# Row maxima for the softmax shift: from element-wise stores through DRAM to a 32x32 transposition and direct transfers

**Profiler page.** How to read it: one execution, slowest core, us unless ns; L and a number is a source line. 1 busy time by engine, 2 the same in 40 slices (tenths; PEclk the granted TensorE clock), 3 DMA queues, 4 the chain that set the end, 5 groups by cost and what they waited for, 6 DMA issues and landing times. The chain is left out here.

```text
span 7409.2 us, 132632 instructions
## 1 busy us (share of the span) xinstructions
PE 6717.0 (91%) x50614; PEld 2534.8 (34%) x50614; DVE 5282.6 (71%) x9650; ACT 4346.4 (59%) x9296; POOL 5441.7 (73%) x5522
## 2 busy tenths in 40 slices
PE   6888989999999999998989998989899887999999
PEld 2233333333333333333333333333333332344443
DVE  6876777777777777777777777777777773466666
ACT  2555656666566666665656665556566555466665
POOL 3777878888888888888878888878888888222222
PEclk8999999999999999999999999999999998899999
DMA  1111111111111111111101111111111100344443
GB/s 29 14 23 23 23 23 23 23 23 22 15 23 23 23 23 23 23 23 23 23 10 23 23 23 23 23 23 23 23 23 23 23 10 16 92 105 107 104 108 93
DMA packets 432600, 248.86 MB, mean 34 GB/s; under 512 B 357097, under 2 KB 415217, under 8 KB 427873
## 3 DMA queue, kind: packets, MB, share of 16 engines
q1 hardware_dynamic: 419680, 214.68, 13.4%
q0 software_dynamic: 12288, 25.71, 1.7%
HBM read 162.70 MB, written 77.59 MB: 32 GB/s over the span
## 5 line engine op out<-in xcount | busy, mean ns | idle before, releaser
L669 ACT ACTIVATE probs<-bank 128x392 f32<-128x392 f32 x6400 | 2813.6, 497 | 2243.5 <-PE bank L722 1830.7
L524 DVE TENSOR_REDUCE part_max<-bank 128x1 f32<-128x448 f32 x5600 | 3190.5, 613 | 753.0 <-PE bank L715 496.9
L435 POOL TENSOR_TENSOR psum<-probs 128x392 f32<-128x392 f32 x2048 | 2085.8, 1018 | 491.8 <-ACT probs L669 448.3
L715 PE MATMUL bank<-ks,qs 96*128 96x448 f16 x5600 | 2080.1, 372 | 366.8 <-DVE part_max L524 321.8
L438 POOL TENSOR_TENSOR psum<-psum,probs 128x392 f32<-128x392 f32 x2048 | 2083.9, 1018 | 381.1 <-ACT probs L669 97.8
L722 PE MATMUL bank<-qs,ks 98*128 98x392 f16 x6400 | 1860.5, 341 | 140.4 <-ACT probs L669 126.8
L731 PE MATMUL bank<-probs,vs 128*32 128x392 f32 x12288 | 1835.0, 524 | 32.3 <-POOL psum L438 18.6
L733 PE MATMUL bank<-psum,ones 128*32 128x392 f32 x4096 | 1807.0, 524 | 0.0
L715 PEld LDWEIGHTS bank<-ks,qs 96*128 96x128 f16 x5600 | 550.7, 98 | 2031.5 <-DVE part_max L524 1408.0
L722 PEld LDWEIGHTS bank<-qs,ks 98*128 98x128 f16 x6400 | 613.6, 100 | 831.0 <-ACT probs L669 331.9
L1042 ACT ACTIVATE h<-l_bank,xin 128x392 f32<-128x392 f32 x1024 | 637.7, 673 | 415.8 <-PE l_bank L1136 415.8
(11 more groups left out here) (147 smaller groups left out, 6114.9 us busy)
## 6 DMA issues: line engine op xcount, KB each, us to landing
xin<-in_x_dram SPq DMA_DIRECT2D x64, 784.0 KB, 9.1
xs<-x_dram SPq DMA_DIRECT2D x512, 98.0 KB, 2.5
xpk<-in_x_dram SPq DMA_DIRECT2D x64, 392.0 KB
t_dram<-t SPq DMA_DIRECT2D x32, 784.0 KB, 4.7
x_dram<-xn SPq DMA_DIRECT2D x32, 784.0 KB, 6.2
res<-t_dram SPq DMA_DIRECT2D x256, 98.0 KB, 2.7
out_dram<-fin POOLq DMA_DIRECT2D x256, 98.0 KB, 2.8
gate_w<-gate_dram SPq DMA_DIRECT2D x64, 98.0 KB, 3.3
```

What stands on the lines that cost most here:

```text
L435: gp.tensor_tensor(into, one, two, ALU.add).then_inc(sum_part, 1)
L524: v.tensor_reduce(part_max[:, b, m:m + 1], m_bank[place.bank()][:, 0:MW], AX.X, ALU.max).then_inc(m_used, 1)
L669: s.activation(probs[:, held(c, k), :], s_bank[n % 3][:, 0:2 * QW], ACT.Exp, scale=scale).then_inc(p_ready, 1)
L715: mm(m_bank[place.bank()][:, 0:MW], qs[par][0:KS, b * P:(b + 1) * P], ks[par][0:KS, m * MW:(m + 1) * MW], start=True, stop=True).then_inc( ...
```

**Old kernel.**

- time, median of 3 runs (lowest to highest): 7406.7 us (7383.8 to 7407.2)
- profiled execution: its own time / span: 7411.0 us / 7409.2 us
- mean granted TensorE clock: 0.959
- TensorE (PE) busy: 6717.0 us, 91%
- VectorE (DVE) busy: 5282.6 us, 71%
- GpSimd (POOL) busy: 5441.7 us, 73%
- ScalarE (ACT) busy: 4346.4 us, 59%
- DMA packets, of them under 512 B: 432600, 357097

**Computes.**

```python
x = x + conv(_gn(x), sign(weight))
t = _to_tokens(x)                                   # 32 x 3136 x 64
# attention on _ln_t(t): Q, K, V with 32 columns each
attn = jnp.einsum('bqu,bku->bqk', Q, K) * scale
w = jax.nn.softmax(attn, axis=-1)
t = t + jnp.einsum('bqk,bku->bqu', w, V) @ W_o + b_o
t = t + ffn(_ln_t(t))                               # 8 experts, softmax gate
```

**Modification.** VectorE writes the four maxima of each query into the first columns of a 128 x 32 tile (whose other columns stay zero) and transposes each of its 32 x 32 squares. ScalarE makes the coarse part in f16 and its multiple in f32, and GpSimd subtracts the two to get the rest. Eight transfers (fewer for the last group of an image), each of up to four pieces of 64 B, go from these tiles straight into `qs`; before it was one store of 2-byte elements to DRAM and one load back. The two small VectorE operations that made the parts are gone. Tiles alternate by `turn`; ScalarE waits for the transfers of two groups earlier.

```diff
-ROW_AFTER = (1.2, 4.1)
+ROW_AFTER = (1.2, 2.2, 3.2, 3.6)
...
-                for n, kind in enumerate(("blockmax", "row")):
+                for n, kind in enumerate(("blockmax", "rowpart", "rowrest", "row")):
                     order.append((place + ROW_AFTER[n], stage, kind, (b // MR,)))
...
+def row_landed(n):
+
+    pieces = 2 * (P // U)
+    last = pieces if S % P == 0 else 2 * (S % P // U)
+    return 16 * (n // NMR + 1) * (last if n % NMR == NMR - 1 else pieces)
...
-        row_max, row_parts = sb("row_max", [P, NMR * MR]), sb("row_parts", [P, 2, NMR, 2, MR], F16)
+        row_max, row_turned, row_whole = sb("row_max", [P, U]), sb("row_turned", [P, 2, U]), sb("row_whole", [P, 2, U])
+        row_parts = sb("row_parts", [P, 2, 2, U], F16)
...
-                        sp.wait_ge(rowmax_ready, im.count(NMR, r + 1))
-                        sp.dma_start(row_dram[par, r, :, 0:size, :].rearrange("t b p -> p t b"), row_parts[:, par, r, :, 0:size],
-                                     allow_slow_non_contiguous=True).then_inc(row_bounced, 16)
-                        sp.wait_ge(row_bounced, im.count(16 * NMR, 16 * r + 16))
-                        sp.dma_start(qs[par][KS:KS + 2, n0:n1], row_dram[par, r].rearrange("t b p -> t (b p)")[:, 0:n1 - n0]).then_inc(row_ready[r], 16)
+                        sp.wait_ge(row_rest_ready, im.count(NMR, r + 1))
+                        turn = im.count(NMR, r) % 2
+                        for t in range(2):
+                            for j in range(P // U):
+                                to = qs[par][KS + t:KS + t + 1, n0:n0 + size * P].rearrange("o (b j i) -> o b j i", j=P // U, i=U)[:, :, j, :]
+                                if n0 + size * P > S and j * U >= S - n0:
+                                    continue
+                                sp.dma_start(to, row_parts[j * U:j * U + size, turn, t, :]).then_inc(row_ready[r], 16)
...
+                    elif kind == "rowrest":
+                        r, = a
+                        turn = im.count(NMR, r) % 2
+                        gp.wait_ge(row_part_ready, im.count(2 * NMR, 2 * r + 2))
+                        gp.tensor_tensor(row_parts[:, turn, 1, :], row_turned[:, turn, :], row_whole[:, turn, :], ALU.subtract).then_inc(row_rest_ready, 1)
...
-                        size = blocks.stop - blocks.start
-                        v.tensor_reduce(row_max[:, blocks], part_max[:, blocks, :], AX.X, ALU.max).then_inc(row_chain, 1)
-                        dve.wait_ge(row_chain, im.count(2 * NMR, 2 * r + 1))
-                        v.tensor_scalar(row_parts[:, par, r, 0, 0:size], row_max[:, blocks], 1.0 / SHIFT_UNIT, None, ALU.mult).then_inc(row_chain, 1)
-                        dve.wait_ge(row_chain, im.count(2 * NMR, 2 * r + 2))
-                        v.scalar_tensor_tensor(row_parts[:, par, r, 1, 0:size], row_parts[:, par, r, 0, 0:size], -SHIFT_UNIT, row_max[:, blocks], ALU.mult, ALU.add).then_inc(rowmax_ready, 1)
+                        size, turn = blocks.stop - blocks.start, im.count(NMR, r) % 2
+                        v.tensor_reduce(row_max[:, 0:size], part_max[:, blocks, :], AX.X, ALU.max).then_inc(row_found, 1)
+                        dve.wait_ge(row_found, im.count(NMR, r + 1))
+                        wait(dve, row_rest_ready, im.count(NMR, r - 1))
+                        v.transpose(row_turned[:, turn, :], row_max[:]).then_inc(row_turned_done, 1)
...
+                    if kind == "rowpart":
+                        r, = a
+                        turn, before = im.count(NMR, r) % 2, im.count(NMR, r) - 2
+                        act.wait_ge(row_turned_done, im.count(NMR, r + 1))
+                        if before >= 0:
+                            act.wait_ge(row_ready[before % NMR], row_landed(before))
+                        s.activation(row_parts[:, turn, 0, :], row_turned[:, turn, :], ACT.Copy, scale=1.0 / SHIFT_UNIT).then_inc(row_part_ready, 1)
+                        act.wait_ge(row_part_ready, im.count(2 * NMR, 2 * r + 1))
+                        s.activation(row_whole[:, turn, :], row_parts[:, turn, 0, :], ACT.Copy, scale=SHIFT_UNIT).then_inc(row_part_ready, 1)
...
                             for r in range(rows_needed(c - 1), rows_needed(c)):
-                                pe.wait_ge(row_ready[r], im.count(16, 16))
+                                pe.wait_ge(row_ready[r], row_landed(im.count(NMR, r)))
```

More of the change, by code:

```diff
@@ L242, in walk, with attention_phase @@
         slot(first.get(n, usual), *(stage_of[n - k] if 0 <= n - k < images else None for k in range(4)))
-def attention_phase(nc, images, x, conv_w, w_q, w_k, w_v, w_o, b_o, ident_in, block_in, pair_in, t2_dram, x2_dram, row_dram, ident, feat, xin, experts):
+def attention_phase(nc, images, x, conv_w, w_q, w_k, w_v, w_o, b_o, ident_in, block_in, pair_in, t2_dram, x2_dram, ident, feat, xin, experts):
     x_rows = x.rearrange("i c (r a) w -> i a c r w", a=2)
@@ L319, in attention_phase @@
         v_done = sem("v_done")
-        rowmax_ready, row_bounced, row_chain = sem("rowmax_ready"), sem("row_bounced"), sem("row_chain")
+        row_found, row_turned_done, row_part_ready, row_rest_ready = (
+            sem(n) for n in ("row_found", "row_turned_done", "row_part_ready", "row_rest_ready"))
         squares_ready, squares_summed, unit_chain, scales_ready = (sem(n) for n in ("squares_ready", "squares_summed", "unit_chain", "scales_ready"))
@@ L470, in _ @@
                 dve.wait_ge(unit_chain, 2)
+                v.memset(row_max[:], 0.0)
                 for j in range(2):
@@ L627, in step @@
                     par = im.parity
-                    if stage == "normalize":
+                    if kind == "rowpart":
[7 more added lines that the diff above has]
+                        s.activation(row_whole[:, turn, :], row_parts[:, turn, 0, :], ACT.Copy, scale=SHIFT_UNIT).then_inc(row_part_ready, 1)
+                    elif stage == "normalize":
                         if kind == "pair":
@@ L1178, in build @@
     x2_dram = nc.dram_tensor("x2_dram", (images, 2, C, HALF), F32).ap()
-    row_dram = nc.dram_tensor("row_dram", (2, NMR, 2, MR, P), F16).ap()
     gate_dram = nc.dram_tensor("gate_dram", (EXP, 2 * RW), F32).ap()
@@ L1188, in build @@
         par = Parameters(nc, sem, xin, w_r, b_r, w1, b1, g1, be1, m1, v1, w2, b2, g2, be2, m2, v2, w3, b3)
-        attention_phase(nc, images, x, conv_w, w_q, w_k, w_v, w_o, b_o, ident_in, block_in, pair_in, t2_dram, x2_dram, row_dram, ident, feat, xin, par)
+        attention_phase(nc, images, x, conv_w, w_q, w_k, w_v, w_o, b_o, ident_in, block_in, pair_in, t2_dram, x2_dram, ident, feat, xin, par)
         expert_phase(nc, images, par, t2_dram, x2_dram, gate_dram, out, ident, feat)
```

**Predicted.** TensorE was taken to set the pace in attention, with VectorE nearly as full; about 50 us gained from VectorE less 10 us for ScalarE gave 40 us less, near 7366 us, range 7315 to 7420.

**Outcome.** New time over old: 0.9367, so faster.

| | before | after |
|---|---|---|
| time, median of 10 runs each, same chip | 7413.8 us (7383.8 to 7444.2) | 6945.1 us (6941.2 to 6947.7) |
| ratio, with its 95% interval | | 0.9367 (0.9349 to 0.9385) |
| span of the profiled execution | 7409.2 us | 6937.6 us |
| mean granted TensorE clock | 0.959 | 0.984 |
| DMA packets, of them under 512 B | 432600, 357097 | 239720, 164584 |

The account below looks back on a forecast made before the run.

Parts of the forecast that it names:

- the rows' landing is not on the path: Attention phase: every group is finished tens of places before the first score needing it, so losing the DRAM bounce gains nothing directly.
- the term put at nothing: Losing the rows' bounce through DRAM, counted as worth nothing directly.
- the relief of VectorE: Block maxima in attention: VectorE saves 0.66 us for each of 224 groups, 148 us; about 50 us reaches the time.
- the reason given: Attention phase: less VectorE work shortens TensorE's wait for a bank at the max products, about 50 us.
- the five groups of seven: Groups in the stretch where VectorE holds TensorE up; they leave 106 us of the 148 us saved on VectorE.
- the 101.9 us: TensorE's wait at the max products for VectorE to free a bank, over 2000 us; what the change can shorten.
- ScalarE's part: Two small activations per group, around 0.2 us each, with a wait between; mostly fitting its idle gap, charged 10 us.
- The way to the other side: ScalarE waits for VectorE's transposition, holding back exponentials; TensorE stands 0.4 us per group, costing 90 us, ending at 7447 us.

**Why the prediction was wrong.**

**The main cause** is a side effect of the removed store, which wrote 2-byte elements that lie side by side in DRAM. In the kernel before it took 14.8 us at the median from its issue to the load that waits for it. In the last 4 us or so of that time ScalarE and VectorE stood although TensorE had finished the products that they wait for: the signal of a finished product reached them late. I call such a stretch a hold. ScalarE stood in this way 120 times for over 1 us, 366 us in sum, and VectorE 86 times, 275 us in sum; in the kernel after, not once. With the store put back into the changed kernel, waited for by nothing on the path, the kernel took 7359.3 us; with the same elements 64 B apart it took 6951.9 us, without a hold; with the store side by side ScalarE stood so 105 times and VectorE 103 times (the kernel before took 7273.4 and 7276.3 us beside them). Those 407 us stand for how close the store's elements lie in DRAM and for nothing else that was changed. In the kernel before, storing pieces of 16 B instead, with VectorE's work as it was, saved 237 us.

**The step that failed** is the sentence that the rows' landing is not on the path, so that losing the bounce through DRAM is worth nothing directly. Its first half holds: in no trace is a wait of TensorE put down to a row transfer. The kernel before with its bounce kept, but with 16-byte pieces stored and slower loads after them (6.7 us each), became 237 us faster (7036.4 against 7273.4 us). The conclusion does not follow. A transfer that nobody waits for was taken as free, and this one slowed engines that have nothing to do with it: the term put at nothing was worth 237 us and, where the store was put back, 407. Where the change itself was measured, it leaves some 384 us of the 469 (an estimate, the 469 less the 85 that the relief of VectorE is worth below). I asked what waits for the transfer, and not what else stands while it is under way. That the kernel would be faster was right for the reason given, but that reason brings under a fifth of the gain.

**The trace of before had the sign.** SyncE's own waits list the store (us in total, times, longest):

```profile
SPq L385 <- DMA row_dram<-row_parts: 3084.2, 212, 18.8
```

That is 14.5 us a time for 2 KB. With 16-byte pieces the same line of the profile reads:

```profile
SPq L387 <- DMA row_dram<-row_parts: 312.9, 224, 6.5
```

And ScalarE and VectorE had waits for which the profile found nothing that ended them ("remote"), 367.6 and 239.1 us at their two main lines, in a kernel on one core. Stretches of over 4 us in which all four compute engines stand were there to be found. The prediction used none of this.

The Trainium skill, in "DMA: Bandwidth & Descriptors", section "Anatomy of one DMA — SWDGE (gpsimd) path", puts the fixed cost of a transfer that GpSimd issues at about 2 us, most of it the target memory's receipt for the write. SyncE issues the stores here; the one with its elements 64 B apart (2.6 us) and the one of 16-byte pieces (1.5 us) lie near that figure, and the store of neighbouring 2-byte elements does not. The same page's section "Specifications" has transfers under 512 B do a read-modify-write. That smallness alone is not the cost here, since the elements 64 B apart are as small.

**The relief of VectorE** was the right mechanism with a size too small. The prediction took two operations of 0.974 us from each group and gave 0.31 us of transposition, 0.66 us in all; the transposition took 0.212 us, so the saving is 0.76 us, 171 us over 224 groups. It let through a little under half, and only for the five groups of seven that fall where VectorE is fullest, 50 us. With the split of the maxima put back on VectorE in the changed kernel, 275 us of its work cost 134 us (7085.6 us against 6951), 49%. By that share the whole relief is worth some 83 us (an estimate), which agrees with the 85 us between the kernel before with 16-byte pieces (7036.4) and the changed kernel with extra transfers that bring no hold (6951). It also agrees with TensorE's wait at its max products for a bank that VectorE must free, here over the whole kernel (us in total, times, longest) for the kernel before, the same with 16-byte pieces, and the kernel after:

```profile
PE bank L715 <- DVE part_max L524: 321.8, 356, 7.0
PE bank L720 <- DVE part_max L529: 187.1, 301, 1.5
PE bank L741 <- DVE part_max L542: 103.0, 208, 1.4
```

Without the holds 135 us of this wait go, and with the relief another 84. So part of the 101.9 us, which the prediction read from 2000 us of the trace as VectorE's load, was VectorE itself standing in holds: at 3108.7 us TensorE had waited 3.74 us for a VectorE that had stood for 4.04. With 16-byte pieces and VectorE's work unchanged, the 2000 us have 64.2 us of this wait. Whether the relief is worth as much while the holds are there isn't shown: with the store put back, the changed kernel was 1.1% slower than the one before.

**ScalarE's part** was near in size: its two operations take 0.23 us each, where 0.2 were counted. No run measures alone the 10 us that were charged for them. Over the whole kernel ScalarE waited 100.0 us, 125 times, for the transposed maxima, and in 2000 to 4000 us no such wait was over 0.8 us. The way to the other side, in which this wait holds the exponentials back for 90 us, did not come: no exponential began more than 2.11 us after its score's end, against 7.49 us before.

**The clock** gave part of it. In the trace of before all four compute engines stood from 3348.0 us, and TensorE until 3352.8; at 3352.2 us its granted clock fell to the lower of its two levels (1.2 and 2.4 GHz), and it rose again at 3359.0. The mean rose from 0.959 to 0.984, with 16-byte pieces alone already to 0.982, and TensorE's busy time fell by 209 us for the same instructions.

What stays open is how such a store delays these signals, and whose. In the kernel before a product of TensorE's began at 3104.07 us, 0.06 us after VectorE had written what it reads, while ScalarE stood from 3102.5 to 3108.3 us for scores that TensorE had made by 3103.7. The trace records no signal of any engine between 3101.2 and 3108.0 us, so its records don't tell which were late. Nor does a run tell how far apart the elements must lie (only side by side and 64 B were tried), or whether it counts that several DMA engines write into the same piece of DRAM. Nor was it tested why the kernel before differs between chips (7413.8 and 7273.4 us) when the kernels without holds hardly do.

**What to carry to other kernels.**

Price a transfer by what stands still while it is under way, not only by who waits for its landing: a store that lands in 15 us, where in other layouts the same data took 1.5 to 2.6, asks for an explanation even far off the path. Don't scatter 2-byte elements side by side into DRAM; write whole pieces and do the turning on chip or in the read, or at least keep the elements apart. On one core, waits whose releaser the profile can't name, on several engines at the same moment, are a stall to explain before any sum is made.

**What the runs showed of the hardware that was not expected.**

- 1024 elements of 2 B stored to neighbouring DRAM addresses took 14.8 us from issue to the load behind it; the same elements 64 B apart took 2.6 us to land, and 128 pieces of 16 B took 1.5 us.
- In the late part of such a store (10.7 us after its issue at the median) signals of TensorE were recorded up to 7.23 us after the product's end; 428 of the 429 that were over 1 us late fell between a store's issue and its load's. ScalarE, idle, stood over 1 us beside a finished score 120 times, 366 us in sum.
- Eight transfers of 128 elements of 2 B, read from DRAM or moved inside SBUF, took 6.7 and 7.7 us each from issue to landing, and no signal of a score was recorded over 1 us late.
